# The last three copies of the attention products, moved from ScalarE to VectorE

**Profiler page.** One profiled execution on the slowest core, in us unless ns is written; L12 is line 12 of the kernel. 1 busy time (PEld: TensorE's weight loads), 2 busy tenths in 40 slices (PEclk: granted clock), 3 DMA queues, 4 the chain that ended last, 5 costly groups with the idle time before them and its releaser, 6 DMA issues.

```text
span 222.1 us, 5349 instructions
## 1 busy us (share of the span) xinstructions
PE 207.8 (94%) x1723; PEld 150.0 (68%) x1723; DVE 139.8 (63%) x376; ACT 133.2 (60%) x289; POOL 113.1 (51%) x203
## 2 busy tenths in 40 slices
PE   7997899999999999999999998988899999999970
PEld 5896767677667757766766774537677777777750
DVE  2877878787778868878877884664662233323330
ACT  2260378888788878888788887863533343434310
POOL 5674755475356546427500011305527777777752
PEclk9999999999999999999999999999999999999996
DMA  5786565859887799965896402002807655543210
GB/s 157 184 189 150 140 182 141 233 154 251 212 215 192 197 254 251 240 170 160 237 258 183 135 4 99 27 26 78 238 25 200 185 146 156 159 133 104 80 45 0
DMA packets 44843, 34.39 MB, mean 155 GB/s; under 512 B 6076, under 2 KB 42831, under 8 KB 44816
## 3 DMA queue, kind: packets, MB, share of 16 engines
q1 hardware_dynamic: 26752, 18.77, 31.8%
q10 hardware_dynamic: 15120, 7.04, 13.0%
q0 software_dynamic: 2944, 8.24, 12.9%
HBM read 16.91 MB, written 7.28 MB: 109 GB/s over the span
## 4 chain that ended last, share of the span: by engine, by line
PE 64%; DMA 8%; POOL 8%; issue 7%; SPq 5%; ACT 3%; DVE 2%; POOLq 1%; ACTq 1%
PE bank L743 12%; PE bank L621 10%; PE bank L609 8%; PE bank L597 8%; PE bank L762 5%; PE bank L764 4%; PE bank L579 3%; SPq L457 3%; PE bank L642 2%; PE bank L734 2%; PE bank L754 2%; DMA stack<-max_rows 2%; ACT probs L824 2%; PE bank L650 2%; DMA stack<-parts 2%
## 5 line engine op out<-in xcount | busy, mean ns | idle before, releaser
L956 DVE TENSOR_REDUCE row_max<-bank 128x2 f32<-128x512 f32 x128 | 84.6, 685 | 16.1 <-PE bank L597 15.4
L824 ACT ACTIVATE probs<-bank 128x512 f32<-128x512 f32 x128 | 75.7, 598 | 18.9 <-PE bank L609 15.4
L597 PE MATMUL bank<-stack 96*128 96x256 bf16 x256 | 49.3, 273 | 1.7 <-DMA stack<-parts 1.6
L609 PE MATMUL bank<-stack 99*128 99x256 bf16 x256 | 48.4, 272 | 0.5 <-DMA stack<-max_rows 0.2
L621 PE MATMUL bank<-probs,v_sb 128*32 128x256 f32 x512 | 34.3, 385 | 0.2 <-ACT probs L824 0.2
L597 PEld LDWEIGHTS bank<-stack 96*128 96x128 bf16 x256 | 21.7, 98 | 13.9 <-DVE row_max L956 6.3
L743 PE MATMUL bank<-gu_sb,gotT 128*128 x92 | 31.1, 460 | 0.0
L323 POOL TENSOR_TENSOR qm<-q_sb,cond_all 128x256 f32<-128x256 f32 x15 | 11.2, 746 | 36.8 <-ACT q_sb L809 36.8
L609 PEld LDWEIGHTS bank<-stack 99*128 99x128 bf16 x256 | 24.0, 97 | 6.9 <-ACT probs L824 3.4
L579 PE MATMUL bank<-ident 128*128 128x128 f32 x148 | 21.3, 286 | 1.8 <-POOL ident L307 1.6
L621 PEld LDWEIGHTS bank<-probs,v_sb 128*32 128x32 f32 x512 | 13.4, 109 | 12.7 <-issue 3.8
(11 more groups left out here) (160 smaller groups left out, 305.0 us busy)
## 6 DMA issues: line engine op xcount, KB each, us to landing
stack<-parts SPq DMA_DIRECT2D x96, 64.0 KB, 3.0
stack<-parts ACTq DMA_DIRECT2D x96, 64.0 KB, 3.1
gu_sb<-in_guT SPq DMA_DIRECT2D x8, 352.0 KB, 4.2
x_sb<-in_x SPq DMA_DIRECT2D x16, 128.0 KB, 3.8
rows_dram<-in_x SPq DMA_DIRECT2D x4, 512.0 KB, 5.1
rows_dram<-h_sb SPq DMA_DIRECT2D x3, 530.0 KB, 4.0
cond_all<-in_cond SPq DMA_DIRECT2D x12, 128.0 KB, 4.1
dn_sb<-in_dnT SPq DMA_DIRECT2D x4, 256.0 KB, 4.0
```

The source lines that it names most:

```text
L597: mm = t_.matmul(bank[h % 2][:, q * T:(q + 1) * T], stack[k][0:ROWS, 0, h, q * P:(q + 1) * P], stack[k][0:ROWS, 1, h, :], start=True, stop ...
L609: mm = t_.matmul(bank[2 + h % 2][:, q * T:(q + 1) * T], stack[k][0:ROWS2, 0, h, q * P:(q + 1) * P], stack[k][0:ROWS2, 1, h, :], start=True ...
L824: a.activation(probs[:, h, :, :].rearrange("p k t -> p (k t)"), bank[2 + h % 2][:, 0:NT * T], ACT.Exp, scale=float(DK) ** -0.5).then_inc(e ...
L956: v.tensor_reduce(row_max[:, b % 2, h, :], bank[h % 2][:, 0:NT * T].rearrange("p (q k) -> p q k", q=NT), AX.X, ALU.max).then_inc(max_done, 1)
```

**Timings so far.**

| what | value |
|---|---|
| median of 3 runs (lowest, highest) | 223.42 us (222.93, 226.29) |
| the profiled execution's own time, its span | 223.85 us, 222.1 us |
| busy PE, DVE, ACT, POOL | 94%, 63%, 60%, 51% |
| ACT copies of the products (L831), each | 0.586 us |
| the last three of them start at | 136.36, 143.28 and 149.99 us |
| DVE reductions of 128x512 f32 from PSUM (L956), mean | 685 ns |
| DVE multiplication to 128x256 f32 from PSUM (L972) at 138.37 | 0.42 us |
| first gather of rows by GpSimd (L412) starts | 151.88 us |
| first turn of gathered rows by TensorE (L734) for tile 1 starts, for a gather it waited for | 157.23 us |

**Task.**

```python
q = xt @ Wq.T                                   # heads of 16
logits = (scale * q q^T * cmask + (1 - cmask) * NEG) * rmask
ctx = softmax(logits) @ q
hidden = transpose(ctx @ Wo.T)
...
logits = hidden @ router_w.T
weight, expert = top1(softmax over the two largest)
out = (silu(h @ gate[expert].T) * (h @ up[expert].T)) @ down[expert].T * weight
x = x + out
```

**Change tried.** For batches 13, 14 and 15 the copy of the products leaves ScalarE's list and enters VectorE's. In step 16 VectorE now copies the last maxima (batch 15) first, then the products of batch 13, then searches the logits of batch 12. In steps 17 and 18 it copies the products of batches 14 and 15 ahead of its search of the logits of batches 13 and 14. TensorE's list is not touched.

```diff
@@ scalar
-                    if h == 1 and there(s - 3):
+                    if h == 1 and there(s - 3) and s < B:
                         copy_products(s - 3)
@@ vector
+            def copy_products(b):
+                dve.wait_ge(pv_done, NG * (b + 1))
+                dve.wait_ge(pvT_done, b)
+                v.tensor_copy(pv_sb[:, :, :].rearrange("p g t -> p (g t)"), bank[PV][:, :]).then_inc(pv_copied, 1)
...
                 for h in range(NH):
                     if there(s):
                         reduce_max(s, h)
+                    if h == 1 and s == B:
+                        copy_max(s - 1)
+                    if h == 1 and s >= B and there(s - 3):
+                        copy_products(s - 3)
                     if h == 1 and there(s - 4):
                         find_top(s - 4)
                         if s >= B:
...
-                    if h == 1 and there(s - 1):
+                    if h == 1 and there(s - 1) and s < B:
                         copy_max(s - 1)
```

**Forecast.** VectorE's routing of early batches was taken to set the end in the last attention steps; delays of 1.0 + 0.7 + 1.1 = 2.8 us, less slack of a few tenths, gave 226.0 us, range 224.5 to 227.3.

**Effect.** Run time went up by 1.7%.

The changed kernel took 228.72 us (median of 4 executions, 227.44 to 231.47) beside 224.31 us for the kernel before; the ratio is 1.0168, 95% interval 1.0105 to 1.0231, so it is slower by 3.8 us (2.4 to 5.2). Medians here are of all executions, but ratios leave out the slow ones (over 1.5% above the fastest of the same kernel), so a ratio is not the quotient of two medians. The 223.42 us that stand ahead of the prediction were the median of the first three executions of the kernel before; 224.31 has the fourth, of 225.19 us, in it. Two later series of the same kernel gave 1.0132 (1.0022 to 1.0243) and 1.0184 (1.0134 to 1.0234).

A forecast was written before the change was run, and what follows sets the result against it.

The forecast's parts named there:

- Step 16: VectorE copies maxima and products before its search, starting about 137.3 instead of 136.23; TensorE's ranking waits, about 1.0 us later.
- Step 17: VectorE's search starts 0.7 us later, products being ready at about 143.25; the context turn waits, so all of it counts.
- Step 18: Search and count of batch 14 come behind the copy; row indices start at about 151.5 instead of 150.38, 1.1 us.
- The price of the copy: VectorE's added copy of 128x512 from PSUM, priced at about 0.67 us by its reductions of that shape (685 ns).
- ScalarE's saving of 0.59 us in each step: Work saved before each step's exponentials; with a copy at half price it would pay back the rest, about 223.3 us.
- a fall of the clock in the longer waits: TensorE's clock falling in its longer waits could bring over 228 us; slower by over 2% had chance 0.12.

**Why the prediction missed.**

The changed kernel is slower by 3.8 us in its first series (ratio 1.0168) and by 3.0 and 4.1 us in two more; 226.0 us was forecast, with 227.3 as the upper end, and 228.72 us was measured. The main cause of the loss is that VectorE's copy of the products stands ahead of routing work that TensorE and the row indices wait for: 2.73 us. The distances here run from the start of the probability matmuls of batch 13 over those of batches 14 and 15 to the first gather of rows; these three pieces are steps 16, 17 and 18, and together the stretch. In the trace of the changed kernel without a fall in it the stretch took 19.39 us instead of 16.66, and in the two others each step in which the clock stayed was longer by the same amount, to 0.02 us. On top comes a fall of TensorE's clock behind the waits that this makes longer: 1.5 to 1.6 us in two of three traces.

- **Step 16, forecast 1.0 us: held.** Putting the copies of the maxima and of the products ahead of the search of the logits was said to hold up the ranking, which stands on TensorE ahead of the turn of these products. The step grew from 6.92 to 7.90 us, and with batches 13 and 15 alone on VectorE again to 7.90. The early copy was of no use: TensorE's list keeps the turn behind the ranking.
- **Step 17, forecast 0.7 us: the delay held, the cost did not.** Without a fall of the clock the step grew from 6.72 to 7.45 us. In one trace of the changed kernel it took 8.91, and with batch 14 alone on VectorE 8.99: TensorE waited 1.50 us for the normalized context instead of 0.59, then ran about 3.4 us at 1.2 GHz instead of 2.4 (granted clock 0.50), and 16 matmuls took 1.93 us instead of 1.07.
- **Step 18, forecast 1.1 us: held.** The row indices came 1.03 us later (3.02 to 4.05 us), and with batches 13 and 15 alone 1.04 us.
- **The price of the copy, forecast 0.67 us: held**, 0.67 to 0.69 us. The Trainium skill says in "VectorE: DVE Perf Modes", section "Why PSUM operands drop a tier", that an fp32 operation with an operand in PSUM runs at the basic rate. The trace agrees: the copy of 128x512 takes as long as the reduction of that shape, 0.685 us.
- **ScalarE's saving of 0.59 us in each step: worth nothing, as the sum took it.** The exponentials it could bring forward wait for TensorE; in step 16 the first of them behind the ranking waited 1.27 us for scores.
- **The step that failed: the clock.** The prediction named a fall of the clock in the longer waits ("could bring over 228"), gave all outcomes over 2% slower together a chance of 0.12, and put the fall at nothing in its sum. The runs showed 1.5 to 1.6 us for it in two of three traces. Of 14 timed executions of the changed kernel 13 had a mean clock of 0.988 or less, of 24 of the kernel before 3. With matmuls of no use put into one or both waits it was 1 of 10, and the clock lost went from 3.7 us on average back to 1.7, with 2.0 before. With batch 14 alone on VectorE it was 6 of 10. So the longer waits bring lost clock, though not each time. In the trace with matmuls in the wait of step 17 alone, a wait of 1.36 us in step 16 passed without a fall.
- **The size of the sum and the range.** The sum of 2.8 us was rounded down to 2.6 for slack, and there was none: 2.73 was measured without a fall. It was added to 223.42 us, the median of three executions; with a fourth the kernel before stood at 224.31. Of the 2.7 us between forecast and result 0.9 are this shift of the base, which is scatter and no mechanism, and 0.1 to 0.2 the rounding down. The other 1.7 are near the 1.5 to 1.6 us of one fall, but no trace of an execution near the median shows what they are. By the ratio the loss was 3.8 us (2.4 to 5.2), and the forecast of 2.6 lies within that interval. The upper end of 227.3 us left room for neither scatter nor a fall.

What the fall costs the whole kernel is not shown. A mean clock does not say where it was lost, and in two of the three traces of the changed kernel some was lost ahead of the change, near 22 and 33 us. With matmuls in the wait of step 17 alone the whole time was 0.6 us less than the changed kernel by the medians and 0.8 us more by the ratios. With matmuls in both waits it was 1.1 us less by the medians and 0.9 by the ratios, with intervals that overlap, and it stayed 3.3 us above the kernel before (2.2 to 4.3), where the delays make 2.73. In both traces with added matmuls the part from the first gather to the end took 0.5 to 0.8 us longer than in the kernel before, with waits for gathered rows. Whether the matmuls bring that or chance does stays open, and so does the rest of the 3.8 us beyond the delays.

The Trainium skill says in "TensorE: Matmul & The Clock Gate", section "What's actually happening", that the array's clock is gated by how busy it has been recently, and that the lower clock is the default, which activity lifts. By that rule filling a wait keeps the clock, and the traces agree as far as they go: the stretch stayed at 1.00 in both kernels with filled waits. It stayed there too in one of three traces of the changed kernel with nothing filled.

**What to carry to other kernels.**

An engine with idle time is not a free place for work: look at what its list holds behind the new instruction and who waits for that. Here a copy of 0.68 us cost 0.98, 0.73 and 1.04 us in the three steps, because each time a serial chain stood behind it, and in steps 16 and 18 that chain also had to wait for what is copied: the turned maxima, and products that came about 0.8 us after the logits were ready to be searched. No run put the copies behind the search and the count, so what VectorE's copy costs there is not known. And price a longer wait of TensorE twice: by its length, and by what the matmuls behind it cost at half the clock (here 1.5 to 1.6 us), since a fall can come in many executions and miss in the one that was traced. When the time of a whole kernel scatters by 1 to 3 us, distances between marks inside a trace resolve hundredths of a microsecond: step 16 took 7.89 to 7.90 us in five traces.

**What the runs showed of the hardware.**

The same list with the same waits (1.36 us in step 16, 1.50 us in step 17) had its clock fall in step 16 in one execution, in step 17 in another and in neither in a third; with the wait of step 17 alone it fell once, in the one trace taken. With the wait of step 16 alone, in two traces, it did not. These three falls lasted about 3.4 us each at the level of 1.2 GHz (the missing shares of the windows sum to 1.70 to 1.71 us) and cost 1.47, 1.60 and 1.54 us.

The same holds ahead of the change, where all these kernels have the same instructions: a wait of 2.26 us for a transfer near 33 us had a fall behind it in the third trace of the changed kernel (missing shares 3.42 us) and none in the trace with matmuls in step 17. That part put the first mark anywhere from 134.06 to 138.59 us in seven traces of the changed kernel and its variants. Single waits of TensorE for transfers into the stacks took up to 2.43 us there, and the two latest marks, 138.19 and 138.59, are those of the two traces with a fall ahead of them. This scatter is as large as the effect that was measured.
